# Five half-height bands with a shared chunk in a two-layer graph network

### What does this kernel compute?

```python
def layer0(user_feat, item_feat, adj, W_item, b_item, W_user, b_user):
    h = item_feat @ W_item.T + b_item
    b = user_feat @ W_user.T + b_user
    return relu(adj @ h + b)

def layer1(H, A, W):
    d = sum(A, axis=1) ** (-0.5)
    return relu((d[:, None] * A * d[None, :]) @ H @ W)

x = layernorm(x + layer0(x, item_feat, adj, W_item, b_item, W_user, b_user))
x = layernorm(x + layer1(x, adj, W))
```

### Which lines change?

All five bands have 64 places. The first band of two neighbouring tiles shares one chunk, so layer 1 gathers two chunks for an even tile and three for an odd one, and layer 2 has one unit per band and tile pair, 5 x 40 for 79 + 4 x 40. The shared chunk of an even tile is gathered with that of the odd tile after it. Where a band of a tile holds more than 64 entries, the rows beyond are moved to the next band: TensorE counts places up to each row (`ranks`), VectorE moves the band ends (`move_rows`), and only then does TensorE compute the offsets, one iteration later than before. Entries are valid by their place against the band's total, no longer by their code. The early units of an iteration are all of even or all of odd bands. The count of faults and the preparation of `root` and `epsd` move from behind the loop into iteration NT + 5, behind the last `norm`.

```diff
-    ENDS = (28, 40, 53, 65, NT)
+    ENDS = (18, 32, 49, 63, NT)
     NBD = len(ENDS)
-    WIDE = NBD - 1
+    FIRST = NBD - 1
...
+    def closes(t):
+        return t % 2 == 1 or t == NT - 1
...
-        return [n] if b == WIDE else [t for t in (2 * n, 2 * n + 1) if t < NT]
...
+        return [t for t in (2 * unit[1], 2 * unit[1] + 1) if t < NT]
+    def known_at(unit):
+        b, last = unit[0], tiles_of(unit)[-1]
+        return last if b == FIRST else merges[merge_of[last]][1] - 1
+    units = [(b, k) for b in range(NBD) for k in range(NP)]
     early, early_sums, order = [], [], []
     for i in range(ITERS - 2):
-        ready = [u for u in units if u not in order and u[0] > 0 and LAST_TILE[u[0]] <= i - 8
-                 and merges[merge_of[tiles_of(u)[-1]]][1] - 1 <= i - 8]
-        mates = collections.Counter(tiles_of(u)[0] // 2 for u in ready)
-        ready.sort(key=lambda u: (-mates[tiles_of(u)[0] // 2], tiles_of(u)[0] // 2, WIDE - u[0], u[1]))
-        now = []
-        for u in ready:
-            tiles_now = sorted({t for v in now + [u] for t in tiles_of(v)})
-            if len(now) < EARLY and len(tiles_now) <= 2 * LSLOTS and apart(tiles_now, now + [u]):
-                now.append(u)
+        options = []
+        for e in range(2):
+            ready = [u for u in units if u not in order and u[0] > 0 and u[0] % 2 == e
+                     and LAST_TILE[u[0]] <= i - 8 and known_at(u) <= i - 8]
+            mates = collections.Counter(u[1] for u in ready)
+            ready.sort(key=lambda u: (-mates[u[1]], u[1], -u[0]))
+            now = []
+            for u in ready:
+                tiles_now = sorted({t for v in now + [u] for t in tiles_of(v)})
+                if len(now) < EARLY and len(tiles_now) <= 2 * LSLOTS:
+                    now.append(u)
+            options.append(sorted(now, key=lambda u: (u[1], u[0])))
+        now = max(options, key=len)
...
             def gather_items(t):
                 r = t % RING
+                n, k = (3 if closes(t) else 2), t // 2
                 pool.wait_ge(s_val, max(t - (RING - 1), 0))
                 pool.wait_ge(s_idx, t + 1)
-                pool.tensor_tensor(vix[r][:, :], rel[r][:, :], tile_base[r][:, :], ALU.add).then_inc(s_vix, 1)
+                pool.tensor_tensor(vix[r][:, 0:n], rel[r][:, 0:n], tile_base[r][:, 0:n], ALU.add).then_inc(s_vix, 1)
                 pool.wait_ge(s_vix, 2 * t + 1)
                 pool.wait_ge(s_agg, max(t - (RING - 1), 0))
-                pool.tensor_tensor(tile_base[r][:, :], tile_base[r][:, :], ring_step[:, :],
+                on = CH if t else 2
+                pool.tensor_tensor(tile_base[r][:, 0:on], tile_base[r][:, 0:on], ring_step[:, 0:on],
                                    ALU.add).then_inc(s_vix, 1)
-                for q in range(CH):
+                for q in range(2):
                     pool.indirect_dma_start(vraw[r][:, q:q + 1], None, adj_flat,
                                             bass.IndirectOffsetOnAxis(ap=vix[r][:, q:q + 1], axis=0)
                                             ).then_inc(s_vg[r], 16)
-                for q in range(CH):
+                if n == 3:
+                    pool.wait_ge(s_valp, max(k - 1, 0))
+                    pool.indirect_dma_start(vraw_p[k % 2][:, :], None, adj_flat,
+                                            bass.IndirectOffsetOnAxis(ap=vix[r][:, 2:3], axis=0)
+                                            ).then_inc(s_vgp[k % 2], 16)
+                for q in range(2):
                     pool.indirect_dma_start(G[r][:, q, 0:D], None, item,
                                             bass.IndirectOffsetOnAxis(ap=jall[:, t * CH + q:t * CH + q + 1], axis=0),
                                             bounds_check=N - 1, oob_is_err=False).then_inc(s_G[r], 16)
+                if n == 3:
+                    pool.wait_ge(s_agg, max(2 * k - 2, 0))
+                    pool.indirect_dma_start(Gp[k % 2][:, 0:D], None, item,
+                                            bass.IndirectOffsetOnAxis(ap=jall[:, t * CH + 2:t * CH + 3], axis=0),
+                                            bounds_check=N - 1, oob_is_err=False).then_inc(s_Gp[k % 2], 16)
...
+            def ranks(t):
+                pe.wait_ge(s_codes, t + 1)
+                pe.wait_ge(s_idx, t)
+                nc.tensor.matmul(psUpto, upto[:, :], cs_all[:, t, 2:NS], start=True, stop=False)
+                nc.tensor.matmul(psUpto, nupto[:, :], cs_all[:, t, 1:NBD], start=False, stop=True).then_inc(s_rank, 1)
             def offsets(t):
-                pe.wait_ge(s_codes, t + 1)
+                pe.wait_ge(s_move, t + 1)
                 pe.wait_ge(s_idx, t)
                 starts, ends = cs_all[:, t, 0:NBD], cs_all[:, t, 1:NS]
                 nc.tensor.matmul(psS[:, 0:NBD], before[:, :], ends, start=True, stop=False)
                 nc.tensor.matmul(psS[:, 0:NBD], nbefore[:, :], starts, start=False, stop=True)
+                nc.tensor.matmul(psTot, ones_m[:, :], ends, start=True, stop=False)
+                nc.tensor.matmul(psTot, nones_m[:, :], starts, start=False, stop=True)
...
             def aggregate(t):
-                r = t % RING
+                r, k, h = t % RING, t // 2, half(FIRST, t)
                 pe.wait_ge(s_M, t + 1)
-                pe.wait_ge(s_G[r], 16 * CH * (t // RING + 1))
+                pe.wait_ge(s_G[r], 16 * 2 * (t // RING + 1))
                 pe.wait_ge(s_aggv, t)
-                for q in range(CH):
-                    last = nc.tensor.matmul(psG, M[t % 2][:, q, :], G[r][:, q, :],
-                                            start=(q == 0), stop=(q == CH - 1))
-                last.then_inc(s_agg, 1)
+                for q in range(2):
+                    nc.tensor.matmul(psG, M[t % 2][:, q, :], G[r][:, q, :], start=(q == 0), stop=False)
+                pe.wait_ge(s_Mp, k + 1)
+                pe.wait_ge(s_Gp[k % 2], 16 * (k // 2 + 1))
+                nc.tensor.matmul(psG, Mp[k % 2][h, :], Gp[k % 2][h, :], start=False, stop=True).then_inc(s_agg, 1)
...
                 if live(i - 2):
-                    entry_fields(i - 2)
+                    offsets(i - 2)
...
+                if live(i - 2):
+                    entry_fields(i - 2)
...
                 if live(i - 1):
-                    offsets(i - 1)
+                    ranks(i - 1)
...
+            def move_rows(t):
+                dve.wait_ge(s_rank, t + 1)
+                link(nc.vector.tensor_tensor(in_band[:, :], cs_all[:, t, 2:NS], cs_all[:, t, 1:NBD], ALU.subtract))
+                link(nc.vector.scalar_tensor_tensor(out=moved[:, :], in0=psUpto, scalar=float(HALFP), in1=in_band[:, :],
+                                                    op0=ALU.is_gt, op1=ALU.mult))
+                nc.vector.tensor_tensor(cs_all[:, t, 1:NBD], cs_all[:, t, 1:NBD], moved[:, :], ALU.add).then_inc(s_move, 1)
             def row_steps(t):
                 dve.wait_ge(s_small, t + 1)
                 dve.wait_ge(s_fld, t)
                 link(nc.vector.tensor_copy(f[:, 1:NFH], psS[:, NBD:]))
                 nc.vector.tensor_tensor(f[:, NFH:NF], psS[:, 2 * NBD:], f[:, 1 + NBD:NFH], ALU.subtract)
                 for b in range(2):
-                    nc.vector.tensor_tensor(steps_m[:, 0:2, half(b, t)],
-                                            iota_e[:, 0:HALFP].unsqueeze(1).to_broadcast([P, 2, HALFP]),
-                                            psS[:, b:WIDE:2].unsqueeze(2).to_broadcast([P, 2, HALFP]), ALU.is_ge)
-                nc.vector.tensor_tensor(steps_m[:, 2, :], iota_e[:, :], psS[:, WIDE:NBD].to_broadcast([P, P]),
-                                        ALU.is_ge).then_inc(s_steps, 1)
+                    last = nc.vector.tensor_tensor(steps_m[:, 0:3 - b, half(b, t)],
+                                                   iota_e[:, 0:HALFP].unsqueeze(1).to_broadcast([P, 3 - b, HALFP]),
+                                                   psS[:, b:NBD:2].unsqueeze(2).to_broadcast([P, 3 - b, HALFP]), ALU.is_ge)
+                last.then_inc(s_steps, 1)
...
                     h = half(b, t)
-                    nc.vector.tensor_tensor(slot[h, 0:2], entry_no[h, 0:2], psF[h, 1 + b:NF + 4 + b:NF + 2], ALU.subtract)
-                link(nc.vector.tensor_tensor(slot[:, 2:3], entry_no[:, 2:3], psF4[:, 2, 1 + WIDE:2 + WIDE], ALU.subtract))
+                    n = 3 - b
+                    nc.vector.tensor_tensor(valid[r][h, 0:n], entry_no[h, 0:n], psTot[h, b:NBD:2], ALU.is_lt)
+                    link(nc.vector.tensor_tensor(slot[h, 0:n], entry_no[h, 0:n],
+                                                 psF[h, 1 + b:2 + b + (n - 1) * (NF + 2):NF + 2], ALU.subtract))
+                if t == NT - 1:
+                    nc.vector.memset(valid[r][half(FIRST - 1, t), 2:3], 0.0)
                 link(nc.vector.tensor_tensor(hit[:, :, :], slot[:, :].unsqueeze(2).to_broadcast([P, CH, SLOTS]),
```

(139 more changed lines are left out.)

1 line of the change is left out of this document (removed).

### What does the profiler show before the change?

One profiled execution on the slowest core, in us unless ns is written; L12 is line 12 of the kernel. 1 busy time (PEld: TensorE's weight loads), 2 busy tenths in 40 slices (PEclk: granted clock), 3 DMA queues, 4 the chain that ended last, 5 costly groups with the idle time before them and its releaser, 6 DMA issues. The chain is left out here.

```text
span 1310.9 us, 20968 instructions
## 1 busy us (share of the span) xinstructions
PE 904.3 (69%) x4587; PEld 528.9 (40%) x4587; DVE 1035.4 (79%) x5383; ACT 891.5 (68%) x1288; POOL 742.8 (57%) x912
## 2 busy tenths in 40 slices
PE   3667766677766666767667767767876787858653
PEld 1234444333333333444434434434444444435442
DVE  3587787887877777888888888988899798764796
ACT  5777787877877777667887678777777777411144
POOL 1335435445354445775566757576675677566774
PEclk9688788877778898787988889887889888565555
DMA  9999999999999999999999999999999997101143
GB/s 381 405 409 408 366 400 405 391 403 409 408 386 402 395 392 391 357 367 398 403 403 388 401 379 388 397 402 405 376 397 395 394 369 225 27 20 34 41 112 88
DMA packets 111476, 443.03 MB, mean 338 GB/s; under 512 B 23664, under 2 KB 64164, under 8 KB 71348
## 3 DMA queue, kind: packets, MB, share of 16 engines
q1 hardware_dynamic: 66004, 410.46, 78.5%
q0 software_dynamic: 22816, 20.92, 5.6%
q10 hardware_dynamic: 22528, 10.25, 2.8%
HBM read 441.75 MB, written 10.24 MB: 345 GB/s over the span
## 5 line engine op out<-in xcount | busy, mean ns | idle before, releaser
L946 ACT ACTIVATE signs<-arena 128x2500 bf16<-128x2500 f32 (+1 forms) x316 | 721.2, 2283 | 67.9 <-DMA arena<-in_adj_dram 55.8
L710 PE MATMUL bank<-signs,pow 128*128 128x500 bf16 (+1 forms) x1580 | 490.1, 451 | 318.5 <-ACT signs L946 316.3
L710 PEld LDWEIGHTS bank<-signs,pow 128*128 128x128 bf16 (+1 forms) x1580 | 155.4, 111 | 530.7 <-ACT signs L946 373.2
L646 POOL DMA_INDIRECT G<-in_L_gnn_item_feat_dram,jall x237 | 237.5, 1002 | 72.2 <-issue 71.9
L642 POOL DMA_INDIRECT vraw<-in_adj_dram,vix x237 | 228.0, 962 | 68.7 <-issue 64.5
L636 POOL TENSOR_TENSOR vix<-rel,tile_base 128x3 uint32<-128x3 uint32 x79 | 15.3, 194 | 290.7 <-DVE vall L1202 252.8
L612 POOL DMA_INDIRECT Gy<-y_scratch,jpair x145 | 146.2, 1008 | 47.3 <-issue 41.4
L1015 ACT ACTIVATE sq<-agg 128x2 f32<-128x2 f32 x79 | 16.0, 202 | 193.0 <-DVE agg L1226 192.7
L612 POOL DMA_INDIRECT Gy<-y_scratch,jall x78 | 78.1, 1002 | 61.1 <-PE bank L797 31.8
L797 PE MATMUL bank<-Gy,My 64*128 64x128 f32 (+1 forms) x576 | 82.8, 333 | 17.4 <-DMA Gy<-y_scratch,jpair 11.5
L738 PEld LDWEIGHTS bank<-G,M 128*128 128x128 f32 x474 | 83.4, 238 | 17.5 <-issue 7.9
(11 more groups left out here) (179 smaller groups left out, 1824.1 us busy)
## 6 DMA issues: line engine op xcount, KB each, us to landing
arena<-in_adj_dram SPq DMA_DIRECT2D x312, 1250.0 KB, 16.3
own<-in_L_gnn_item_feat_dram ACTq DMA_DIRECT2D x78, 64.0 KB
y_scratch<-arena ACTq DMA_DIRECT2D x78, 64.0 KB, 8.1
arena<-in_x_dram SPq DMA_DIRECT2D x9, 512.0 KB, 16.2
out_dram<-arena SPq DMA_DIRECT2D x18, 256.0 KB, 2.4
vraw<-in_adj_dram,vix POOLq DMA_INDIRECT x237
G<-in_L_gnn_item_feat_dram,jall POOLq DMA_INDIRECT x237
Gy<-y_scratch,jpair POOLq DMA_INDIRECT x145, 4.7
```

The costliest lines, as they stand in the source:

```text
L646: pool.indirect_dma_start(G[r][:, q, 0:D], None, item, bass.IndirectOffsetOnAxis(ap=jall[:, t * CH + q:t * CH + q + 1], axis=0), bounds_ch ...
L710: last = nc.tensor.matmul(psM[t % 2][:, 0:CW], pow2[0:n, blk, :], src[0:n, j * CW:(j + 1) * CW], start=(blk == 0), stop=(blk == NB - 1))
L946: nc.scalar.activation(signs[k % SIGN_RING][0:n, :], piece[k % ADJ_RING][0:n, :], ACT.Sign, accum_out=sgn_all[0:n, t, p:p + 1]).then_inc(s ...
```

### What were the times without the change?

| | us |
|---|---|
| median of three runs | 1314.94 |
| lowest and highest | 1313.78, 1315.1 |
| profiled execution, its time | 1312.53 |
| its span in the profile | 1310.9 |
| VectorE busy | 1035.4 (79%) |
| TensorE busy | 904.3 (69%) |
| ScalarE busy | 891.5 (68%) |
| GpSimd busy | 742.8 (57%) |
| last piece of the adjacency signed | 1131 |

### What did the forecast say?

Full DMA engines were taken to bound the stream until about 1115 us, then a drain and GpSimd's last gathers from about 1219 us. The sum was 1315 - 10 - 4 - 1 + 3 = 1303 us, range 1284 to 1324.

### What happened to the run time?

Slower: a run takes 15.2% more time than it did.

The changed kernel takes 1515.82 us (median of four runs, 1506.98 to 1521.03) and the kernel before 1315.02 us in the runs beside it. The ratio is 1.1518, with a 95% interval of 1.1456 to 1.1581: the kernel became 15% slower. I had forecast 1303 us, in a range of 1284 to 1324.

A forecast was written before the change was run, and what follows sets the result against it.

The forecast's parts named there:

- The added turn between TensorE and VectorE: Per tile, for moved rows: 3 us lost over two or three drain turns; 0.4 us of VectorE per stream tile, hidden.
- The slow side: Stream: VectorE stalls some 2 us every second tile for shared values; 1321 us in all; 0.29 chance of slower by over 0.2%.
- Eight fewer late gathers: End of the kernel, GpSimd in layer 2: about 8 fewer gathers miss the drain, 10 us off the end.
- smaller turns: In the drain after the stream: the last turns hold fewer chunks, 2 to 5 us gained.
- The moved count of faults: In the drain: its 5.6 us of VectorE moves into idle time, but GpSimd was the path; 0 to 2 us gained.
- Fewer value gathers: In the stream: fewer gathers of values save DMA time, 0 to 4 us.

### Why was the prediction wrong?

**The main cause, which the prediction lacked.** For each tile TensorE computes small products, the offsets and then the entry fields, from which VectorE lists the tile's entries, and it folds the signs that ScalarE takes of a later tile. The change moved the offsets behind the first fold of the later tile, and the entry fields from behind that tile's first fold to behind its third. These folds wait for ScalarE's signs, the signs stand in ScalarE's queue behind the square root of an older tile, the square root waits for VectorE's residual, and the residual stands in VectorE's queue behind the listing of entries, which needs the offsets and the entry fields. That is a closed loop, and from 300 to 900 us a turn of it took 17.3 us on average in the changed kernel, where the square roots of the kernel before followed each other every 14.3 us. The order alone, put into the kernel before with its bands and its work untouched, raised it from 1315.4 to 1494.86 us. Putting both of TensorE's pieces back, and moving VectorE's work on the shared chunk's values (their scatter matrix) behind its search of the next tile, brought the changed kernel from 1515.82 to 1310.44 us with the same 22031 instructions. The Trainium skill says the same of the engines in "Trainium Architecture — The Big Picture", in the section "Inside one NeuronCore": each has its own instruction stream and they meet only at semaphores. This trace agrees: the offsets do not need the fold's result, they merely follow it in one queue, and in the turn read the fold had just waited 4.12 us for its sign while VectorE waited 4.16 us for the offsets.

**The added turn between TensorE and VectorE costs about 1 us a tile in the drain, and some 0.4 us of VectorE a tile in the stream, hidden behind the full DMA engines.** This is the step that failed: the overlap. I priced the new round trip by its instructions and checked VectorE's busy time against a tile's 13.5 us. The busy time did fit: it rose by 18 us over the whole kernel, 0.23 us a tile. What did not fit was the length of the loop, mostly waits: VectorE waited 254.6 us for the offsets where it had waited 64.4. The round trip itself did fit too: with the three pieces of work moved, VectorE waited 42.9 us for the count of places that the change added and 7.3 us for the offsets. The diff showed both moved lines, and I read them as places in a queue, not as new conditions on VectorE. The stream, to the end of the last sign, grew by 219.3 us.

**The slow side: VectorE waits some 2 us in every second tile for the values of the shared chunk, and the kernel takes 1321 us.** The mechanism was right and its size was not. The wait was 61.0 us over 38 turns, 1.6 us each. Moving only the work on these values behind VectorE's search of the next tile gave 1470.65 us, 45 us less. But with TensorE's order put back and this work left early, the kernel still took 1395.56 us and this wait was 136.1 us. So it alone would have made the kernel 6% slower, 85 us above the 1310.44 us with this work moved as well; I had allowed 30 us. The reason is a second loop, by the turn read in the changed kernel: VectorE lists entries, the last of three gathers of values in GpSimd's queue has landed 9.5 us after the indices, and 8 us of VectorE's work follow to the next entries, 17.5 us in all. I had counted the 2 us of waiting as if the values' landing time were fixed, but in a loop it moves with VectorE.

**Eight fewer late gathers take 10 us off the end.** Right in direction. Ten fewer were late, 46 for 56, and from the last store of y to the end the kernel took 85.3 us for 102.4: 17.1 us less. Ten gathers at 1.3 us would be 13 of them, by an estimate; no run took the gathers alone, and the other 4 us are not accounted for.

**The drain gains 2 to 5 us from smaller turns and loses 3 to the new round trip.** Mis-sized: the sum had 1 us less in balance, and from the last sign to the last store of y it took 69.6 us for 77.3, 7.7 us less. How much of that is the smaller turns was not tried apart.

**The moved count of faults gains 0 to 2 us.** It wasn't run alone and stays open.

**Fewer value gathers save 0 to 4 us in the stream.** No run shows a gain. With the three pieces of work moved, the DMA engines moved 392 GB/s from 300 to 900 us where the kernel before moved 393.

**What stays open.** With the three pieces of work moved, the stream still ended 18.5 us later than before (1149.7 for 1131.2 us). The two kernels stay within some 7 us of each other to about 800 us (the 51st square root starts at 796.12 us, before at 797.16), the 60th starts 9 us later than before and the 71st 18 us; from 900 to 1000 us the DMA share was 0.95 there and 1.00 before. This takes back most of the 25 us won behind the stream (154.7 us for 179.7), which is why that kernel is only 0.35% faster. Which wait makes it was not tested. The granted clock was 0.74 from 300 to 900 us in the changed kernel, 0.83 before, and 0.83 again once the three pieces were moved. The folds became slower with it: each of their matmuls took 497 ns, before 451. A slower fold is itself a part of the loop, so some of the 205 us may be the clock's, but no run parts the two. The clock alone does not set the time: with only the shared chunk's work moved it was 0.71, lower than in the changed kernel, and the kernel took 45 us less. "TensorE: Matmul & The Clock Gate" of the Trainium skill, in "HAM oscillation — how this bites in real kernels", describes waits that lower TensorE's clock again and again. Between the kernels before and after this case agrees only in that VectorE's and ScalarE's waits grew as the clock fell; TensorE's own waits for signs were 316.3 us before and 318.2 after, and with the offsets alone put back they were 153.3 us at a clock of 0.71. So what lowered it here stays open.

### What carries over to other kernels?

Before moving a piece of work within an engine's queue, write down what that queue waits for just ahead of the new place, and follow it back; if the chain comes back to the engine that will consume the work, the loop's length, waits included, is the new period, however little anyone is busy. Judge a software pipeline by its longest loop and not by the busiest engine: when DMA share, clock and every engine's busy share fall together, look for such a loop. Cut every place at which it closes before judging one, since a single cut may change nothing: here putting the offsets alone back was worth 4 us, within the spread of the runs, and all three places together 205.

### What did the runs show that I had not expected?

Loops of nearly equal length hide each other. Against the 1515.82 us of the changed kernel, putting the offsets alone back gave 1511.62 us, moving VectorE's work on the shared values alone 1470.65, both 1439.61, putting back the offsets and the entry fields 1395.56, and all three 1310.44 us. The parts don't add: 45 us for the work on the shared values when the loop through the signs stood, 85 us when it was cut. The entry fields' place was not tried alone; with the other two put back it was worth 129 us.
